# Two attention layers on one core: new head order, other order in the first two units, last values in two banks

**Profile.** The page is one execution under the profiler, slowest core; times in us unless marked ns, Lnnn a source line. Parts: engine busy times, 40 slices in busy tenths (PEclk is TensorE's granted clock), DMA queues, the critical chain, the costliest instruction groups (busy, mean ns, idle before and its releaser), DMA issues.

```text
span 198.4 us, 3332 instructions
## 1 busy us (share of the span) xinstructions
PE 181.6 (92%) x1243; PEld 95.8 (48%) x1243; DVE 141.7 (71%) x203; ACT 100.0 (50%) x137; POOL 125.1 (63%) x81
## 2 busy tenths in 40 slices
PE   8789897998699989999799979999799999999992
PEld 7556542635344544355444634354445644455450
DVE  1798877558876598867895698767895479283653
ACT  2475663725435365654546255655646274456400
POOL 4252326595649946998399947998399939907101
PEclk9999999999789999999999999999999999999999
DMA  6332303100003300150003300150003400210111
GB/s 194 124 77 59 78 2 78 31 1 0 5 0 83 77 2 3 40 120 3 0 6 92 65 0 0 42 119 3 0 15 81 123 0 0 54 56 8 44 56 53
DMA packets 7104, 8.90 MB, mean 45 GB/s; under 512 B 1656, under 2 KB 4144, under 8 KB 7088
## 3 DMA queue, kind: packets, MB, share of 16 engines
q1 hardware_dynamic: 5936, 7.64, 15.7%
q10 hardware_dynamic: 1152, 1.05, 1.7%
HBM read 1.58 MB, written 1.05 MB: 13 GB/s over the span
## 4 chain that ended last, share of the span: by engine, by line
PE 69%; DVE 23%; DMA 4%; issue 2%; POOL 0%; SPq 0%; DVEq 0%; POOLq 0%
PE ps_attn L816 26%; DVE part_max L572 10%; PE ps_max L759 8%; PE ps_scores L793 5%; PE ps_scores L804 4%; PE ps_scores L797 4%; PE ps_scores L795 4%; PE ps_misc L747 4%; PE ps_scores L739 4%; DVE stats L528 3%; DVE prob_sum L587 3%; PE ps_misc L822 3%; DMA keys<-keys 2%; DMA xs<-x_dram 2%; PE ps_scores L805 1%
## 5 line engine op out<-in xcount | busy, mean ns | idle before, releaser
L303 POOL TENSOR_TENSOR prob_sum<-prob_sum,probs 128x1024 f32<-128x1024 f32 x42 | 99.7, 2374 | 38.1 <-ACT probs L429 26.9
L572 DVE TENSOR_REDUCE part_max<-ps_max 128x2 f32<-128x1024 f32 x60 | 73.4, 1224 | 30.4 <-PE ps_max L760 30.2
L429 ACT ACTIVATE probs<-ps_scores 128x1024 f32<-128x1024 f32 x62 | 60.8, 1026 | 55.9 <-PE ps_scores L805 55.8
L816 PE MATMUL ps_attn<-probs,vals 128*64 128x512 f32 x256 | 63.0, 611 | 0.0
L759 PE MATMUL ps_max<-keys,q_hi 64*128 64x512 f32 x60 | 27.7, 461 | 9.8 <-DVE part_max L572 9.3
L816 PEld LDWEIGHTS ps_attn<-probs,vals 128*64 128x64 f32 x256 | 15.6, 137 | 31.3 <-issue 21.6
L760 PE MATMUL ps_max<-keys,q_hi 64*128 64x512 f32 x60 | 27.8, 463 | 0.0
L759 PEld LDWEIGHTS ps_max<-keys,q_hi 64*128 64x128 f32 x60 | 11.1, 185 | 29.3 <-DVE part_max L572 22.8
L793 PE MATMUL ps_scores<-q_hi,keys 64*128 64x512 f32 x62 | 25.2, 406 | 0.0
L794 PE MATMUL ps_scores<-q_hi,keys 64*128 64x512 f32 x62 | 25.1, 405 | 0.0
L798 PE MATMUL ps_scores<-q_hi,keys 64*128 64x512 f32 x62 | 24.3, 392 | 0.0
(11 more groups left out here) (117 smaller groups left out, 287.3 us busy)
## 6 DMA issues: line engine op xcount, KB each, us to landing
keys<-keys SPq DMA_DIRECT2D x32, 128.0 KB, 2.3
rden<-quarter_rden SPq DMA_DIRECT2D x44, 32.0 KB, 1.9
xs<-x_dram SPq DMA_DIRECT2D x4, 256.0 KB, 4.4
out_dram<-xs SPq DMA_DIRECT2D x3, 256.0 KB, 2.1
layer<-layers_dram ACTq DMA_DIRECT2D x2, 194.5 KB, 3.8
rden<-quarter_rden ACTq DMA_DIRECT2D x12, 32.0 KB, 2.1
q_row<-max_rows SPq DMA_DIRECT2D x14, 2.0 KB
const_sb<-consts_dram ACTq DMA_DIRECT2D x1, 128.0 KB, 5.0
```

Of the source, the lines that this page charges most:

```text
L303: pool.tensor_tensor(total[:, :], total[:, :], probs[t][:, :], ALU.add).then_inc(added, 1)
L429: act.activation(probs[t][:, :], scores_buffer(u, t)[:, :], ACT.Exp, scale=SCALE).then_inc(exp_done, 1)
L572: dve.tensor_reduce(part_max[u % 2][:, at:at + 2 * JS + 1:2 * JS], ps[:, :].rearrange("p (g n) -> p g n", g=2), AX.X, ALU.max, negate=True ...
L816: mm = pe.matmul(ps_attn[half * C:(half + 1) * C, :], v, probs[t][:, cols], start=(t == 0), stop=(t == TILES - 1))
```

**Timings so far.**

| what | value |
|---|---|
| time before, median of three | 198.61 us (198.59 to 199.63) |
| the profiled execution's own time | 200.24 us |
| its span | 198.4 us |
| TensorE (PE) busy | 181.6 us, 92% of the span |
| VectorE (DVE) busy | 141.7 us, 71% |
| GpSimd (POOL) busy | 125.1 us, 63% |
| ScalarE (ACT) busy | 100.0 us, 50% |
| chain of waits by engine | PE 69%, DVE 23%, DMA 4%, issue 2% |

**Computes.**

```python
def layer(x, ...):                      # x: 4 x 64 x 1024
    h = group_norm(x, 32 groups)        # two channels by 1024 positions share a mean and a variance
    q, k, v = Wq h + bq, Wk h + bk, Wv h + bv
    s = (q^T k) * 64 ** -0.5            # 1024 x 1024 for each image
    o = softmax(s) v
    return x + Wo o + bo
out = layer1(layer0(x))
```

**Modification.** The head: the load of x for image 0 and of layer 0's parameters go first on one queue, and the loads of layer 1 and of the constants wait until image 0 is there. The norm of unit 0 is made half on ScalarE and half on VectorE. The statistics are exchanged between partition halves by a `tensor_reduce` over one element in place of a copy. The eight approximate maxima of unit 0 come in the order 0, 1, 2, 4, 5, 6, 3, 7; six of the eight row blocks are turned after six maxima, the last two into another bank, and the six main products of the first score tile are issued between them.

Units 0 and 1: their order of `scores`, `values`, `max_after`, `project` is rewritten; `values(0, 6)` and `values(0, 7)` move into unit 1, and `values(1, 6)`, `values(1, 7)` stay in unit 2.

The tail: the last unit's values are written as 256 columns into two banks; its sums are added on VectorE for tiles 3 to 6 (before, GpSimd added tiles 2 and 3 and VectorE tiles 4 to 6 into a second buffer), so the sums' products on TensorE read two tiles instead of three; the reciprocals are spread in one go; and the last multiplication and addition are made on VectorE half by half.

```diff
-    TAIL_ADDS = (4, 2)
+    TAIL_ADDS = (4, 1)
+    HEAD_MAX = [0, 1, 2, JS, JS + 1, JS + 2, 3, JS + 3]
+    READY = 3 * P
...
         def _(sp):
-            for b in range(B):
+            sp.dma_start(xs[:, slot(0)], x[0]).then_inc(x_in[0], 16)
+            sp.dma_start(layer[0][:, :], layer_params[0]).then_inc(params_in[0], 16)
+            for b in range(1, B):
                 sp.dma_start(xs[:, slot(b)], x[b]).then_inc(x_in[b], 16)
...
+            def apply_norm_first():          # ScalarE, the other half on VectorE
+                act.wait_ge(affine_ready, 1)
+                act.activation(h[:, 0:HALF // 2], xs[:, 0:HALF // 2], ACT.Identity, bias=shift[:, 0:1],
+                               scale=gain[:, 0:1]).then_inc(h_ready, 1)
...
             def stage_first(u):
+                act.wait_ge(head_turned, 1)
+                act.activation(q_row[u % 2][:, 0:READY], ps_misc[:, 0:READY], ACT.Copy)
                 act.wait_ge(max_turned, u + 1)
-                act.activation(q_row[u % 2][:, :], ps_misc[:, :], ACT.Copy).then_inc(max_staged, 1)
+                act.activation(q_row[u % 2][:, READY:HALF], ps_attn[:, 0:HALF - READY], ACT.Copy).then_inc(max_staged, 1)
...
-                dve.tensor_copy(stats[0:C, 12:24], stats[C:P, 0:12]).then_inc(stat_step, 1)
-                dve.tensor_copy(stats[C:P, 12:24], stats[0:C, 0:12]).then_inc(stat_step, 1)
+                for here, there in ((low, high), (high, low)):
+                    dve.tensor_reduce(stats[here, 12:24], stats[there, 0:12].rearrange("p (n s) -> p n s", s=1),
+                                      AX.X, ALU.max).then_inc(stat_step, 1)
...
-            partial_max(0, 0, ps_max)
-            partial_max(0, 1, ps_scores[1])
-            for m in range(2, 5):
-                keep_warm(4)
-                pe.wait_ge(max_done, m - 1)
-                partial_max(0, m, (ps_max, ps_scores[1])[m % 2])
-            keep_warm(2)
+            head_max(0)
+            head_max(1)
+            keep_warm(4)
+            head_max(2)
             pe.wait_ge(q_full, 1)
             pe.wait_ge(k_full, 1)
             project(1)
-            pe.wait_ge(max_done, 4)
-            partial_max(0, 5, ps_scores[1])
+            head_max(3)
...
+            turn_first(ps_misc, range(JS - 1), head_turned)
             max_after(7, 1, 0)
-            turn_first(0)
             pe.wait_ge(q_full, 2)
             pe.wait_ge(k_full, 2)
+            scores_main(0, 0)
+            pe.wait_ge(wvo_set, 1)
+            pe.wait_ge(max_joined, 1)
+            turn_first(ps_attn, [JS - 1], max_turned)
...
+            scores(1, 0)                     # unit 1, new order
+            scores(1, 1)
+            max_after(2 * TILES + 2, 2, 2)
+            values(0, 6)
+            values(0, 7)
+            max_after(2 * TILES + 3, 2, 3)
+            scores(1, 2)
+            scores(1, 3)
...
+            def half_values(t, v, c):
+                for half in range(2):
+                    at = half * HALF + c * HALF // 2
+                    mm = pe.matmul((ps_attn, ps_misc)[c][half * C:(half + 1) * C, 0:HALF // 2], v,
+                                   probs[t][:, at:at + HALF // 2], start=(t == 0), stop=(t == TILES - 1))
+                return mm
...
             def denominators_last():
-                pe.wait_ge(quarter_done, 2 * LAST)
-                pe.wait_ge(added, added_count(LAST, EARLY - 1))
-                quarter_sums(prob_sum[LAST % 2], True, False)
-                pe.wait_ge(late_added, TILES - EARLY - 2)
-                quarter_sums(late_sum, False, False)
+                pe.wait_ge(late_added, TILES - 4)
+                quarter_sums(ps_max[:, HALF:HALF + HALF // 2], prob_sum[LAST % 2], True, False)
                 pe.wait_ge(exp_done, TILES * UNITS)
-                quarter_sums(probs[TILES - 1], False, True).then_inc(den_mm, 1)
+                quarter_sums(ps_max[:, HALF:HALF + HALF // 2], probs[TILES - 1], False, True).then_inc(den_mm, 1)
...
             spread_last(0)
-            values(LAST, 6)
             spread_last(1)
-            values(LAST, 7)
+            values_last(0)
+            values_last(1)
```

More of the change, by code:

```diff
@@ L73, in attention_pair @@
         moments = sb("moments", [P, 2])
-        neg_mean = sb("neg_mean", [P, 1])
+        mean_gain = sb("mean_gain", [P, 1])
+        eps = sb("eps", [P, LAYERS])
         var_eps = sb("var_eps", [P, 1])
@@ L108, in attention_pair @@
         ones_set = sem("ones_set")
+        ones_r_set = sem("ones_r_set")
         half_set = sem("half_set")
-        ones_r_set = sem("ones_r_set")
+        eps_set = sem("eps_set")
         wvo_zero = sem("wvo_zero")
@@ L143, in attention_pair @@
         max_joined = sem("max_joined")
+        head_joined = sem("head_joined")
+        head_turned = sem("head_turned")
         max_turned = sem("max_turned")
@@ L271, in _ @@
             for n in range(LAYERS):
+                pool.memset(eps[:, n:n + 1], EPS[n]).then_inc(eps_set, 1)
+            for n in range(LAYERS):
                 pool.memset(wvo[n][:, :], 0.0).then_inc(wvo_zero, 1)
@@ L461, in _ @@
             copy_v(1)
+            bias_x(0)
+            bias_x(1)
             copy_setup(1)
             stage_first(0)
-            bias_x(1)
             for w in range(UNITS):
@@ L478, in _ @@
                 exp(w, 3)
-                if 0 < w and prep:
+                if prep:
                     apply_norm(w + 2)
[L481 to L484, removed]
                 exp(w, 4)
@@ L499, in _ @@
                     stage_max(1)
[L500 to L507, removed]
+            act.wait_ge(last_spread, 1)
+            act.wait_ge(tail_normed, 2)
+            act.activation(rden[:, :], ps_max[:, HI], ACT.Copy).then_inc(last_rden, 1)
             at = (LAST + B) * HALF
-            act.wait_ge(tail_final, 3)
+            act.wait_ge(tail_final, 4)
             act.dma_start(out[B - 1, :, HALF // 2:HALF], xs[:, at + HALF // 2:at + HALF]).then_inc(stored, 16)
@@ L527, in group_stats, with join_stats @@
                 dve.wait_ge(stat_step, base + 2)
-                dve.tensor_copy(stats[0:C, 12:24], stats[C:P, 0:12]).then_inc(stat_step, 1)
-                dve.tensor_copy(stats[C:P, 12:24], stats[0:C, 0:12]).then_inc(stat_step, 1)
+                low, high = slice(0, C), slice(C, P)
+                for here, there in ((low, high), (high, low)):
+                    dve.tensor_reduce(stats[here, 12:24], stats[there, 0:12].rearrange("p (n s) -> p n s", s=1),
+                                      AX.X, ALU.max).then_inc(stat_step, 1)
+            def join_stats(u):
+                base = STEPS * u
                 dve.wait_ge(stat_step, base + 4)
+                if u:
+                    dve.wait_ge(rstd_ready, u)
                 dve.bn_aggr(moments[:, :], stats[:, :]).then_inc(stat_step, 1)
                 dve.wait_ge(stat_step, base + 5)
+                dve.wait_ge(eps_set, LAYERS)
+                n = u // B
+                dve.tensor_scalar(var_eps[:, :], moments[:, 1:2], eps[:, n:n + 1], None, ALU.add).then_inc(var_ready, 1)
+                dve.wait_ge(params_in[n], 16)
                 if u:
-                    dve.wait_ge(rstd_ready, u)
-                dve.tensor_scalar(var_eps[:, :], moments[:, 1:2], EPS[u // B], None, ALU.add).then_inc(var_ready, 1)
-                dve.tensor_scalar(neg_mean[:, :], moments[:, 0:1], -1.0, None, ALU.mult).then_inc(stat_step, 1)
+                    dve.wait_ge(affine_ready, u)
+                dve.tensor_scalar(mean_gain[:, :], moments[:, 0:1], layer[n][:, NORM_W:NORM_W + 1], -1.0,
+                                  ALU.mult, ALU.mult).then_inc(stat_step, 1)
             def affine(u):
@@ L574, in part, with join_first, join_second @@
                                   negate=True).then_inc(max_done, 1)
+            def join_first():
+                dve.wait_ge(max_done, TILES - 2)
+                dve.wait_ge(cols_zero, 1)
+                cols = max_cols[:, :].rearrange("p (n t c) -> p n t c", n=2, c=C)
+                parts = part_max[0][:, :].rearrange("p (n t s) -> p n t s", n=2, s=2)
+                dve.tensor_reduce(cols[:, :, 0:JS - 1, 0], parts[:, :, 0:JS - 1, :], AX.X,
+                                  ALU.min).then_inc(head_joined, 1)
+            def join_second():
+                dve.wait_ge(max_done, TILES)
+                cols = max_cols[:, :].rearrange("p (n t c) -> p n t c", n=2, c=C)
+                parts = part_max[0][:, :].rearrange("p (n t s) -> p n t s", n=2, s=2)
+                dve.tensor_reduce(cols[:, :, JS - 1, 0], parts[:, :, JS - 1, :], AX.X,
+                                  ALU.min).then_inc(max_joined, 1)
             def join(u, joined):
@@ L591, in reciprocal @@
                 cols = slice(c * P, (c + 1) * P)
+                sums = ps_misc[:, cols] if u < LAST else ps_max[:, HALF + c * P:HALF + (c + 1) * P]
                 if c == 0:
@@ L595, in reciprocal @@
                         dve.wait_ge(rden_in, 128 * u)
```

(240 more changed lines are left out.)

55 lines of the change are left out of this document (23 added, 32 removed).

**After the run.** The kernel now needs 5.5% less time.

The changed kernel took 188.17 us (median of 4 runs, 187.15 to 188.29) against 198.84 us before in the same comparison: a ratio of 0.9446 (95% interval 0.9402 to 0.9489), so 5.5% faster, 10.7 us. The forecast was 194.5 us with 192.6 to 197.2 as range.

A forecast was written before the change was run, and what follows sets the result against it. The prediction took TensorE to bound the steady units; 198.6 - 2.0 (units 0 and 1) - 1.0 (head) - 0.9 (tail) = 194.7 us, with 194.5 us likeliest because the gaps in units 0 and 1 held more, range 192.6 to 197.2.

The forecast's parts named there:

- the tensor engine bounds the steady units: Steady units: TensorE is busy 21.11 of 22.2 us at full clock, so the change acts only outside them.
- Units 0 and 1: First row product to 68.13 us: spreading tiles and maxima like steady units removes waits and a clock dip, about 2.0 us.
- The mechanism: Units 0 and 1: TensorE waits on VectorE's maxima and the clock falls behind them, together the missing 2.3 us.
- the yardstick: Units 0 and 1: two steady units take 44.4 us; with value tiles unfinished, the stretch would take 42.5 us.
- Head: Start to first row product at 23.30 us: queue order, split norm and early turning shorten the chain, 1.0 us net.
- Tail: Kernel's end: fewer sum products save 0.5 us, values in two banks 0.7 us; net 0.9 us.
- The feared cost of narrower value products: Tail: narrower value products may cost up to 0.3 us by more weight loads.
- The rival of the forecast: Early crossed maximum and idle TensorE lower head clock, VectorE's additions delay last sums: near 199.5 us; within 0.5% 0.06, slower 0.06.

**Why the prediction was wrong.**

**The forecast was 194.5 us (192.6 to 197.2), and the kernel took 188.17 us. The main cause is the exchange of the statistics, which the forecast passed over.** In the kernel before, a copy of 64 x 12 elements on VectorE did not end before GpSimd's running addition of 128 x 1024 elements had. It took 1.41 to 1.65 us in place of 0.17 in each of units 2 to 5. VectorE's maxima came later by that much, and TensorE waited for them, 0.99 us at one place in unit 3. With a `tensor_reduce` over one element in its place, and nothing else changed, the kernel before went from 198.8 to 193.8 us; with the copies put back, the changed kernel went from 188.2 to 193.5 us; and a spare copy that nobody needs, laid under GpSimd's additions in each of units 2 to 5, together with a twin of 0.17 us beside an idle GpSimd, made the changed kernel 6.3 us slower.

The Trainium skill, page "SBUF — State Buffer", section "Who interferes with whom", says that a VectorE copy in a two-port mode and a GpSimd instruction need the same port pair, that the later one is fully blocked until the first ends, and that `tensor_reduce` on trn2 takes no part in this. The traces agree with both halves: each slow copy, in the kernel before and in the two runs that had copies under additions, ended 0.02 to 0.04 us after GpSimd's addition, and the reduces took 0.35 us for two under one. That the port is what the copy waits for is the page's account; the runs show the wait, its end and the operations that have it.

**Failed step: "the tensor engine bounds the steady units".** The row showed 21.11 us busy of 22.2, and this was read as a bound. The unit went to 20.65 us, below even the busy time. From one values' projection to the next it is 22.09 us before and 20.65 after, so the copy's price was 1.44 us a unit; 1.09 us of it showed as idle time in the row and the rest as busy time. The chain of waits before had the line that tells it, 1.63 us in the statistics' first copy in a steady unit, between two maxima, and the profile's page gave that copy's line (L528) 3% of the chain. Next to it stood an equal instruction of a tenth of that time. The new exchange is named in the change, but the forecast's terms were confined to the head, units 0 and 1 and the tail, so 5 us (5.1 with the exchange alone, 5.4 with it taken back) had no term in the sum at all.

**Units 0 and 1: expected 2.0 us, measured 3.8 us in the medians (4.5 in the two traces).** The mechanism was right: between the first row product and unit 3's projection, TensorE's idle time before the maxima's products fell from 3.7 us to 0.9, and the clock of 0.61 in 52 to 54 us is full now. The size was too small because the yardstick was the old steady unit of 22.2 us, which held the copy's wait itself. At 20.65 us for a unit, two units less two value tiles make 39.4 us; the stretch takes 40.4 us against 44.8. With the copies put back in the changed kernel it took 42.3 us, which is 2.6 us gained and near the 2.0 expected: the rest needs the new exchange too, since the new order lays one more exchange under an addition.

**Head: expected 1.0 us, the traces show 0.6 us, and like with like 1.3 to 2.0 us.** The profiled execution of the changed kernel lost something by itself. The 28 warming products (products that nobody reads) took 3.18 us, up to 8.73 us, and the first projection waited behind them although its input was there at 7.06 us. In the profile of the same head with only the copies put back, the same products took 1.84 us, the projection began at 6.90 us, and the first row product came at 21.32 us instead of 22.71. The old head has both cases as well. Where its 24 warming products took 1.61 us, the first row product came at 23.30 us and, with the one-element maxima alone, at 23.05; where they took 2.82 us, with the new order added, it came at 24.30. (In a further profile of the old head, with a stretch of half clock in it, it came at 24.63.) So the new head is worth 1.7 to 2.0 us where the first products are fast. Where they are slow it is worth 1.3 to 1.6 us (24.30 against 22.71 and, with the spare copies, 23.05). The forecast was too low, and the 0.6 us compare a fast start with a slow one.

**Tail: expected 0.9 us, the traces show 1.1 us.** The sums went from 1.43 to 1.00 us, near the forecast's 0.95. The feared cost of narrower value products did not come: four pieces of 0.58, 0.43, 0.43 and 0.43 us make 1.87 us for two tiles, the same as before. Together head and tail are worth 1.8 us in the medians (189.98 us with the maxima and the order alone, 188.17 us with all), against 1.9 us forecast for the two. The two medians come from different comparisons whose ratios to the kernel before, 0.9526 and 0.9446, have overlapping intervals, so the near match says little. The two profiled executions, both with slow first products, are 2.9 us apart (191.14 and 188.20 us).

In the medians, then: exchange 5.1 us, order of units 0 and 1 3.8 us, head and tail 1.8 us. That these make 10.7 us is no check, since each is the difference to the one before. The rival of the forecast did not come about in either half. In the head, the crossed maximum that is now the fourth began as soon as TensorE reached it (at 14.66 us), and the clock is 1.00 up to the first row product. In the tail, the last sums (at 177.74 us) follow the value products without a wait for VectorE's additions.

**What to carry to other kernels.**

Look for an instruction whose time is a multiple of its equals with the same shape, and lay its end beside what the neighbouring engine is doing: here a tiny copy on VectorE took up to 2.01 us under an addition of about 2.4 us on GpSimd. A one-element `tensor_reduce` made the same move without the wait. And before a unit is taken as bound by an engine that is 95% busy, ask what the missing 5% wait for. Here VectorE's path was too long by the copy, and taking 1.45 us out of it (1.63 + 0.17 less 0.35) shortened the unit by 1.44 us.

**What the runs showed of the hardware that was not expected.**

The wait depends on the operation and not on VectorE as such: under GpSimd's additions, the copy of 64 x 12 took up to 2.01 us, and the reduces of the same shape took 0.35 us for two. A `tensor_scalar` on one element per partition with an immediate took 0.15 us there; whether that is by its operation or by its shape, no run shows.

TensorE's first products differ between executions of the same code on TensorE. In the head of the kernel before, 24 warming products took 1.61 us; with the maxima and the new order put into that kernel, which leaves TensorE's head as it was, the same 24 took 2.82 us, while the granted clock reads 1.00 in both. Timelines of the two, kernel before first:

```profile
5.11 1.61 PE L728 MATMUL ps_scores<-ones 128*64 128x64 f32 x24
```
```profile
5.49 2.82 PE L749 MATMUL ps_scores<-ones 128*64 128x64 f32 x24
```

The Trainium skill, page "TensorE: Matmul & The Clock Gate", section "What's actually happening", says that the number of slow first products varies between runs of one kernel. These two traces agree in that the time differs; the page lays the slowness to a lower clock, and the granted clock of 1.00 in both traces does not show one. What decides it in an execution was not tried.
